# Two cross attentions rewritten around smaller key groups and paired TensorE rows, with the softmax denominators of the first taken from sums of two chunks that GpSimd adds

## What was changed

Both attentions are rewritten. Keys are prepared in groups of 512, two groups ahead of the units, over batch borders too, and go to a key stack with four slots; the loops over units are written out instead of being hardware loops. The second attention takes the transposed context that the first left in SBUF. One unit's scores are four matmuls on 64 rows and 256 columns instead of two on 128 rows and 512 columns. Values are read with 8 or 9 columns a head straight from their tile, so GpSimd's copies are gone; in the second attention the ninth column of ones gives the denominators, as one of the 32 did before. In the first, GpSimd adds the exponentials of two successive chunks, and TensorE sums that sum instead of each of the two; the ring of exponentials has eight slots there. The output of a batch is transposed before it is divided by the denominators.

```diff
-                kstack = sb("kstack", [P, 2, RT, S2], F16)
-                v = sb("v", [P, 2, NCH, D])
-                v_ring = sb("v_ring", [P, 2, H, 32])
...
+                kstack = sb("kstack", [P, SLOTS, RT, GK], F16)
+                v = sb("v", [P, SLOTS, CPG, H, DH + 1])
...
-                e_ring = sb("e_ring", [P, 4, 8, P])
...
+                RING = 8 if masked else 4
+                e_ring = sb("e_ring", [P, RING, 2, 2, 2, P])
...
+                        def stack_keys(m):
...
+                    def sum_pairs(pool, b):
+                        for pair in range(b * NU // 2, (b + 1) * NU // 2):
+                            n = pair // 2 * 4 + pair % 2
+                            pool.wait_ge(exp_out, n + 3)
+                            if pair >= 4:
+                                pool.wait_ge(mixed_out, n - 5)
+                            nc.gpsimd.tensor_tensor(
+                                e_sum[:, pair % 4, :, :, :, :].rearrange("p i r j t -> p (i r j t)"),
+                                e_ring[:, n % RING, :, :, :, :].rearrange("p i r j t -> p (i r j t)"),
+                                e_ring[:, (n + 2) % RING, :, :, :, :].rearrange("p i r j t -> p (i r j t)"),
...
+                                nc.gpsimd.tensor_copy(mask_bf[:], mask_i[:, b % 2, :]).then_inc(mask_bf_out, 1)
...
-                        def score(b, n, c, hf):
...
+                        def score(n):
+                            m, hf = n // UPG, n % 2
...
+                            if n >= 2:
+                                pe.wait_ge(exp_out, t["exp_out"] + n - 1)
                             for rr in range(2):
                                 r = 2 * hf + rr
-                                last = nc.tensor.matmul(
-                                    bank[r][:], cols(kstack[:, b % 2, r, :], c, P),
-                                    q_blocks[:, b % 2, r, :, :].rearrange("p j t -> p (j t)"), start=True,
-                                    stop=True)
+                                for i in range(2):
+                                    rows = slice(64 * i, 64 * i + 64)
+                                    last = nc.tensor.matmul(
+                                        bank[2 * hf + i][:, 256 * rr:256 * rr + 256],
+                                        kstack[rows, m % SLOTS, r, chunk * P:(chunk + 1) * P],
+                                        q_pairs[rows, n // NU % 2, r, :, :].rearrange("p j t -> p (j t)"), start=True,
+                                        stop=True)
...
-                            hf = k % 2
...
+                        def mix(n):
+                            m, hf, k, b = n // UPG, n % 2, n % 4, n // NU
...
+                            pair = n // 4 * 2 + hf
...
+                            if masked:
+                                if chunk % 2:
+                                    pe.wait_ge(sums_out, pair + 1)
+                                    for c in range(4):
+                                        nc.tensor.matmul(acc[32 * c:32 * c + DH + 1, 2 * hf * P:(2 * hf + 2) * P],
+                                                         den_col[:], e_sum[:, pair % 4, c // 2, :, c % 2, :],
+                                                         start=False, stop=False, skip_group_check=True)
+                                pe.wait_ge(weighted_out, t["weighted_out"] + n + 1)
+                            else:
+                                pe.wait_ge(exp_out, t["exp_out"] + n + 1)
+                            wide = DH if masked else DH + 1
+                            pv_in = g_ring if masked else e_ring
...
-                                    last = nc.tensor.matmul(bank[4][32 * c:32 * c + 32, r * P:(r + 1) * P],
-                                                            v_ring[:, k // 2, 4 * r + c, :], pv_in[:, k, 4 * rr + c, :],
-                                                            start=False, stop=False, skip_group_check=True)
-                            if masked:
-                                for c in range(4):
-                                    last = nc.tensor.matmul(
-                                        bank[5][32 * c:32 * c + 32, 2 * hf * P:(2 * hf + 2) * P], ones32[:],
...
-                        def spread_queries(b):
...
-                            for j in range(4):
-                                last = nc.scalar.activation(q_blocks[:, b % 2, :, j, :], q_parts[:], ACT.Copy,
-                                                            scale=quarter_rows[:, j:j + 1])
-                            last.then_inc(q_blocks_out, 1)
...
+                        def queries_join(b):
...
+                            for i in range(2):
+                                nc.vector.scalar_tensor_tensor(
+                                    out=q_pairs[:, b % 2, :, i, :], in0=q_hi[:], scalar=hi_sign[:, i:i + 1],
+                                    in1=q_low[:, i, :, :], op0=ALU.mult, op1=ALU.add).then_inc(q_pairs_out, 1)
...
+                        def exponentials(n):
...
+                                act.wait_ge(key_bias_out, t["key_bias_out"] + 2 * (b + 1))
+                            if masked and n >= RING:
+                                act.wait_ge(weighted_out, n - RING + 1)
+                                act.wait_ge(sums_out, (n - RING) // 4 * 2 + n % 2 + 1)
+                            if n >= RING:
...
+                        def weigh(n):
...
+                            dve.wait_ge(exp_out, t["exp_out"] + n + 1)
+                            if n >= 4:
+                                dve.wait_ge(mixed_out, t["mixed_out"] + n - 3)
+                            nc.vector.tensor_tensor(
+                                g_ring[:, k, :, :, :, :].rearrange("p i r j t -> p (i r j) t"),
+                                e_ring[:, n % RING, :, :, :, :].rearrange("p i r j t -> p (i r j) t"),
+                                bcast(gpT[:, m % SLOTS, n % UPG // 2, :], 1, 8), ALU.mult).then_inc(weighted_out, 1)
```

More of the change, by code:

```diff
@@ L97, in perceiver_kernel @@
         x_moved = sem("x_moved")
[L99 to L153, removed]
@@ new lines, in perceiver_kernel, with constants_dve @@
+        low_rows_ready = sem("low_rows_ready")
+        def constants_dve(dve):
+            nc.vector.memset(minus_half[:], -0.5).then_inc(const_ready, 1)
+            nc.vector.memset(zero_bf[:], 0.0).then_inc(const_ready, 1)
+            nc.vector.memset(ones32[:], 1.0).then_inc(const_ready, 1)
+            nc.vector.memset(ones_bf[:], 1.0).then_inc(const_ready, 1)
+            nc.vector.memset(den_col[:], 0.0).then_inc(const_ready, 1)
+            dve.wait_ge(const_ready, 5)
+            nc.vector.memset(den_col[:, DH:DH + 1], 1.0).then_inc(const_ready, 1)
+            dve.wait_ge(pool_const_ready, 2)
+            in_pairs = ident[:].rearrange("p (i j k two) -> p i j k two", i=2, j=2, two=2)
+            for j in range(2):
+                nc.vector.tensor_reduce(low_rows[:, j:j + 1], in_pairs[:, :, j, :, 1], AX_XY,
+                                        ALU.add).then_inc(low_rows_ready, 1)
+                nc.vector.tensor_reduce(pair_rows[:, j:j + 1], in_pairs[:, :, j, :, :], AX_XYZ,
+                                        ALU.add).then_inc(low_rows_ready, 1)
+            dve.wait_ge(low_rows_ready, 4)
+            nc.vector.scalar_tensor_tensor(out=hi_sign[:], in0=low_rows[:], scalar=-2.0, in1=pair_rows[:], op0=ALU.mult,
+                                           op1=ALU.add).then_inc(low_rows_ready, 1)
+            dve.wait_ge(low_rows_ready, 5)
@@ L158, in perceiver_kernel, with layer_norm_stats, layer_norm_pool, layer_norm_rows @@
         norms = []
+        def layer_norm_stats(dve, k):
+            dve.wait_ge(x_moved, 16)
+            for b in range(B):
+                nc.vector.bn_stats(bn[:, b, :], x[:, b, :]).then_inc(ln_stats, 1)
+            dve.wait_ge(ln_stats, (2 * k + 1) * B)
+            for b in range(B):
+                nc.vector.bn_aggr(mv[:, b, :], bn[:, b, :]).then_inc(ln_stats, 1)
+            dve.wait_ge(ln_stats, (2 * k + 2) * B)
+            nc.vector.tensor_scalar(var_eps[:], mv[:, :, 1], EPS, None, ALU.add).then_inc(ln_var_ready, 1)
+        def layer_norm_pool(pool, k):
+            pool.wait_ge(const_ready, 1)
+            pool.wait_ge(ln_var_ready, k + 1)
+            nc.gpsimd.tensor_tensor(rstd[:], var_eps[:], minus_half[:], ALU.pow).then_inc(ln_rstd_ready, 1)
+        def layer_norm_rows(dve, k):
+            dve.wait_ge(ln_rstd_ready, k + 1)
+            for b in range(B):
+                nc.vector.tensor_scalar(xn[:, b, :], x[:, b, :], mv[:, b, 0:1], rstd[:, b:b + 1],
+                                        ALU.subtract, ALU.mult).then_inc(xn_ready, 1)
+        def layer_norm_pe(pe, k):
+            for b in range(B):
+                pe.wait_ge(xn_ready, k * B + b + 1)
+                last = nc.tensor.transpose(bank[0][:, b * P:(b + 1) * P], xn[:, b, :], ident[:])
+            last.then_inc(xn_transposed, 1)
```

(171 more changed lines are left out.)

908 lines of the change are left out of this document (396 added, 512 removed).

## What the kernel has to compute

```python
        q = _split_heads(query @ wq_k + wq_b, H)
        k = _split_heads(key_in @ wk_k + wk_b, H)
        v = _split_heads(value @ wv_k + wv_b, H)
        logits = jnp.einsum('bhqd,bhkd->bhqk', q, k) / jnp.sqrt(jnp.asarray(dh, q.dtype))
        neg = (1.0 - mask.astype(q.dtype)) * -1000000000.0
        logits = logits + neg[:, None, :, :]
        attn = jax.nn.softmax(logits, axis=-1)
        attn = attn * group_prob[:, None, :, :]
        out = jnp.einsum('bhqk,bhkd->bhqd', attn, v)
        out = out.transpose(0, 2, 1, 3).reshape(query.shape[0], -1, H * dh)
        return out @ wo_k + wo_b
...
        scores = jnp.einsum('bhqd,bhkd->bhqk', q, k) / jnp.sqrt(jnp.float32(HD))
        probs = jax.nn.softmax(scores, axis=-1)
        ctx = jnp.einsum('bhqk,bhkd->bhqd', probs, v)
        return ctx.transpose(0, 2, 1, 3).reshape(hidden_states.shape[0], -1, NH * HD)
...
    x = x + _L0_xattn_ref(_layernorm(x, axis=-1), ctx_1024, ctx_1024, fside_BxSxS2_0, mask_BxSxS2_ik1, L0_xattn_wq_k, L0_xattn_wq_b, L0_xattn_wk_k, L0_xattn_wk_b, L0_xattn_wv_k, L0_xattn_wv_b, L0_xattn_wo_k, L0_xattn_wo_b)
    x = x + _L0_attn_ref(_layernorm(x, axis=-1), L0_attn_Wq, L0_attn_Wk, L0_attn_Wv, L0_attn_Wg, L0_attn_bg, L0_attn_Wdl, L0_attn_Lparam, L0_attn_Wo, L0_attn_ln_g, L0_attn_ln_b)
    x = x + _L0_ffn_ref(_layernorm(x, axis=-1), L0_ffn_Wg, L0_ffn_W1, L0_ffn_b1, L0_ffn_A1, L0_ffn_B1, L0_ffn_W2, L0_ffn_b2, L0_ffn_A2, L0_ffn_B2, L0_ffn_W3, L0_ffn_b3, L0_ffn_A3, L0_ffn_B3)
    x = x + _L1_xattn_ref(_layernorm(x, axis=-1), ctx_1024, L1_xattn_Wq, L1_xattn_bq, L1_xattn_Wk, L1_xattn_bk, L1_xattn_Wv, L1_xattn_bv)
    x = x + _L1_attn_ref(_layernorm(x, axis=-1), L1_attn_weight_qkv, L1_attn_out_w, L1_attn_out_b)
    x = x + _L1_ffn_ref(_layernorm(x, axis=-1), L1_ffn_gate_w, L1_ffn_Wg, L1_ffn_Wu, L1_ffn_Wd)
    return x
```

## The kernel as it stood

| what | value |
| --- | --- |
| time, median of 3 (lowest to highest) | 874.87 us (873.79 to 876.13) |
| profiled execution: its time, its span | 875.58 us, 873.9 us |
| busy over the span: PE, DVE, ACT, POOL | 720.3, 380.0, 413.3, 92.3 us |
| first attention: first exponential, start of the next layer norm | 48.91 us, 314.55 us |
| second attention: inputs transposed, first exponential, last mixing, x written | 550, 578.22, 761.5, 774.4 us |
| PE busy in 60 to 160 us, in 590 to 660 us | 98.32 of 100 us, 68.94 of 70 us |
| ACT busy in the same two stretches | 69.81 us, 58.01 us |
| DVE busy in the same two stretches | 77.03 us, 14.62 us |

### One profiled run, no edit

How to read it: one execution, slowest core, us unless ns; L and a number is a source line. 1 busy time by engine, 2 the same in 40 slices (tenths; PEclk the granted TensorE clock), 3 DMA queues, 4 the chain that set the end, 5 groups by cost and what they waited for, 6 DMA issues and landing times. The chain is left out here.

```text
span 873.9 us, 18795 instructions
## 1 busy us (share of the span) xinstructions
PE 720.3 (82%) x7412; PEld 413.9 (47%) x7412; DVE 380.0 (43%) x608; ACT 413.3 (47%) x511; POOL 92.3 (11%) x165
## 2 busy tenths in 40 slices
PE   3689999999999727970899998679999999825398
PEld 2445545545544414660566555445454544413265
DVE  2367877977978912231400045421214140333134
ACT  1356777766767305410110122358888888602121
POOL 3102311212123000000000000101010101000000
PEclk9789999999999959995755599699999999966599
DMA  5453342331310032207000000363333232000400
GB/s 168 131 124 109 98 101 95 97 87 62 90 45 1 2 109 96 97 1 172 1 0 1 0 1 1 91 144 98 98 92 81 63 82 51 1 16 0 145 1 12
DMA packets 53158, 58.15 MB, mean 67 GB/s; under 512 B 9032, under 2 KB 35552, under 8 KB 52576
## 3 DMA queue, kind: packets, MB, share of 16 engines
q1 hardware_dynamic: 53088, 57.17, 24.2%
HBM read 46.34 MB, written 10.81 MB: 65 GB/s over the span
## 5 line engine op out<-in xcount | busy, mean ns | idle before, releaser
L1053 DVE TENSOR_TENSOR xa_g_ring<-xa_e_ring,xa_gpT 128x1024 f32<-128x1024 f32 x128 | 158.1, 1242 | 48.4 <-ACT xa_e_ring L946 46.0
L946 ACT ACTIVATE xa_e_ring<-banks,xa_key_bias 128x1024 f32<-128x1024 f32 x128 | 142.5, 1114 | 40.3 <-PE banks L782 39.4
L782 PE MATMUL banks<-xa_q_blocks,xa_kstack 128*128 128x512 f16 x512 | 155.1, 386 | 4.6 <-issue 2.6
L946 ACT ACTIVATE xa_e_ring<-banks 128x1024 f32<-128x1024 f32 x128 | 129.4, 1021 | 19.8 <-PE banks L782 14.5
L684 POOL COPY xa_v_ring<-xa_v 128x128 f32 x128 | 69.1, 541 | 382.6 <-PE banks L801 194.9
L796 PE MATMUL banks<-xa_g_ring,xa_v_ring 128*32 128x128 f32 x2048 | 83.3, 280 | 5.8 <-DVE xa_g_ring L1053 4.5
L796 PE MATMUL banks<-xa_e_ring,xa_v_ring 128*32 128x128 f32 x2048 | 82.3, 279 | 0.0
L801 PE MATMUL banks<-xa_e_ring,ones 128*32 128x256 f32 x1024 | 79.8, 381 | 0.0
L796 PEld LDWEIGHTS banks<-xa_g_ring,xa_v_ring 128*32 128x32 f32 x2048 | 49.1, 109 | 60.7 <-issue 53.1
L796 PEld LDWEIGHTS banks<-xa_e_ring,xa_v_ring 128*32 128x32 f32 x2048 | 48.2, 109 | 53.4 <-issue 50.5
L782 PEld LDWEIGHTS banks<-xa_q_blocks,xa_kstack 128*128 (+1 forms) x512 | 35.5, 98 | 75.4 <-issue 70.1
(11 more groups left out here) (282 smaller groups left out, 855.4 us busy)
## 6 DMA issues: line engine op xcount, KB each, us to landing
xa_kstack<-k_scratch SPq DMA_DIRECT2D x64, 256.0 KB, 5.4
xa_ctx_rows<-in_ctx_dram SPq DMA_DIRECT2D x32, 256.0 KB, 3.5
k_scratch<-xa_k SPq DMA_DIRECT2D x32, 256.0 KB, 2.3
xa_mask_i<-in_mask_BxSxS_ik_dram SPq DMA_DIRECT2D x4, 1024.0 KB, 6.0
xa_gp<-in_fside_BxSxS_dram SPq DMA_DIRECT2D x16, 256.0 KB, 3.4
ret_lam_scratch<-ret_lam SPq DMA_DIRECT2D x4, 512.0 KB, 4.0
ret_lamw<-ret_lam_scratch SPq DMA_DIRECT2D x4, 512.0 KB, 5.0
ffn_w<-in_L_ffn_W_dram SPq DMA_DIRECT2D x1, 1024.0 KB
```

The source lines that it names most:

```text
L782: last = nc.tensor.matmul(bank[r][:], cols(kstack[:, b % 2, r, :], c, P), q_blocks[:, b % 2, r, :, :].rearrange("p j t -> p (j t)"), start ...
L946: nc.scalar.activation(e_ring[:, k, :, :].rearrange("p (r c) t -> p r (c t)", r=2), banks[:, 2 * (k % 2):2 * (k % 2) + 2, :], ACT.Exp, bia ...
L1053: nc.vector.tensor_tensor(g_ring[:, k, :, :], e_ring[:, k, :, :], bcast(weights, 1, 8), ALU.mult).then_inc(weighted_out, 1)
```

## A guess before measuring

TensorE was taken to bound both attentions before; afterwards VectorE and GpSimd in turn would pace the first. From 874.9 us, -50 in the second attention and +40 in the first gave about 863 us, range 800 to 898.

## On the chip

Change in run time: +0.62%.

The median is 880.64 us (877.93 to 884.26) against 874.67 us (873.33 to 877.0) for the kernel before, run beside it: ratio 1.0062, 95% interval 1.0042 to 1.0082. The kernel is slower by 0.6%, just beyond the noise, and so little because a large gain and a large loss nearly cancel.

| stretch | before, us | after, us | difference |
| --- | --- | --- | --- |
| first attention: start to first exponential | 48.9 | 22.6 | -26.3 |
| its 128 units | 251.0 | 342.9 | +91.9 |
| its end, to the next layer norm | 14.6 | 12.1 | -2.5 |
| the stages between (not changed) | 230.6 | 229.4 | -1.2 |
| second attention: start to first exponential | 33.1 | 17.0 | -16.1 |

A forecast was written before the change was run, and what follows sets the result against it.

The forecast's parts named there:

- the two exclude each other: First attention: GpSimd and VectorE's weighing shut each other out; a cast takes 2.88 us instead of 1.89 when meeting one.
- The size of an add: First attention: GpSimd's add of two 1024-element tiles taken as 2.3 us, between a 0.95 us lower bound and 2.9.
- The step that failed: First attention's units: 64 pairs at 4.8 us in turn, casts and key and value work, about 326 us against 252: +74.
- The other two terms: First attention's units: weighings and GpSimd's work in turn, 312 us; half of VectorE's key and value work, some 14 us.
- The earlier start: First attention, before the first exponential: the earlier start gives back 28 us.
- The shorter end: First attention, after its units: the shorter tail gives back 6 us.
- The second attention: Whole second attention: -50 us, from units at about 1.23 us (26 us less), earlier start (18) and shorter tail (6).
- The start: Second attention: starting after two key groups instead of four, without context transposes, gives some 18 us.
- the end: Second attention, after its units: the shorter tail gives 6 us.
- The named way to slower: Row halves do not run side by side, second attention keeps 1.43 us a unit, TensorE's clock drops in first: 895 us.
- The other part of it: First attention: TensorE, idle a third of the time, is granted a lower clock; part of the 895 us case.
- The sum: Whole kernel: 874.9 - 50 + 40, about 863 us; chances 0.60 faster, 0.07 within 0.3%, 0.33 slower.

## Review

### Why the prediction was wrong, point by point

The prediction was 863 us, 12 us faster than before, as the sum of -50 us in the second attention and +40 us in the first. The kernel took 880.64 us against 874.67.

**The main cause of the outcome.** GpSimd's 64 adds and VectorE's 128 weighings by `group_prob` in the first attention shut each other out. Without the adds, with TensorE summing every unit itself and all else as changed, the kernel took 771.57 us. With the adds replaced by fills as long, under the same waits but reading nothing, it took 784.95 us, and a weighing fell from 2.0 to 1.24 us. With the adds kept but their sums used four units later, so that TensorE waited for GpSimd hardly at all, it took 869.26 us. It is therefore what GpSimd reads while VectorE reads two tiles, and for 11 us at most the lateness of the sums, that turns a gain of 103 us into a loss of 6. That the two exclude each other had been read rightly from the trace before, where a mask cast of 1.89 us took 2.88 us beside a weighing, and the weighing behind it 2.68 us instead of 1.23. The cast also speaks for the reading as the cause and not the arithmetic, which a fill leaves out too: it reads a tile and adds nothing. The Trainium skill (SBUF — State Buffer, section "Who interferes with whom") says that "A DVE instruction with two SBUF inputs contends with a GpSimd instruction that reads SBUF", not with one that only writes; the fills and the adds here agree with both halves, 1.24 and 2.0 us a weighing.

**The size of an add was right.** It was put at 2.3 us, with 0.95 us as the lower bound, 1.9 us if each input costs a pass and 2.9 us with a start like that of a two-input instruction on four elements; undisturbed it took 2.34 us. The Trainium skill (GPSIMD Engine Reference, section "3.1 Elementwise — side-by-side cycle accounting") gives 4497 ns for 2048 elements, by estimate 2.25 us for 1024, and the trace bears that out within 4%.

**The step that failed: the time in which neither engine works was put at nothing.** The units of the first attention were forecast at 326 us, 74 more than before, and took 342.9, 91.9 more. The forecast added 64 turns of two weighings and an add (306 us), three casts (6 us) and half of VectorE's key and value work (some 14 us), as if one of the two engines were always at work. In the kernel after, by the timelines of the two engines laid over each other, neither works in 25.3 of the 342.9 us, and 19.4 of these end with an exponential that VectorE waits for. That is more than the 17 us that the forecast was short of.

The other two terms were off too, and partly cancel. Weighings and GpSimd's work together fill 296.3 us and not 312, since an instruction that waits for the other engine still overlaps the end of it, by 0.14 us in a weighing that took 3.37 us. VectorE's other work takes 21.3 us beside neither instead of 14: of its 29.3 us of key and value work 11.5 ran beside GpSimd's work, 39% and not half.

Why the engines run empty is argued and not shown. TensorE issues scores only two units ahead of the mixing, and eight slots in the ring of exponentials don't change that, so what holds TensorE up also delays the next exponentials: 120.7 us of GpSimd's idle time ended with one. Using the sums four units later, so that TensorE no longer waited for them, left 117.2 us of that, and brought the time in which neither works from 25.3 to 17.8 us and the units to 333. A longer lead of the scores was not tried.

**Query work is held as well.** These rows of the kernel after, between 65 and 300 us, show instructions of VectorE that prepare the queries:

```profile
L1058 DVE SCALAR_TENSOR_TENSOR xa_q_pairs<-xa_q_hi,hi_sign,xa_q_low 128x512 f16<-128x512 f16 x6 | 10.5, 1781 | 0.0
...
L1050 DVE COPY xa_q_live<-xa_q_rows 128x512 f32<-128x512 f32 x2 | 3.0, 1488 | 0.0
```

In the second attention, where GpSimd is idle, the same two instructions took 745 and 418 ns. The first reads two tiles, the second copies one to another; the key and value instructions, which read a PSUM bank and one tile, kept their lengths of 741 and 679 ns.

**The ends of the first attention.** The earlier start was forecast at -28 us and brought -26.3. The shorter end was forecast at -6 and brought -2.5. With the units, +40 became +63.0.

**The second attention was right in kind and a little small.** It was forecast at -50 us and brought -55.0. The units were put at 26 us less and took 31.2 less: the two halves of the rows do run side by side, four matmuls of 64 rows and 256 columns in 0.39 us where two of 128 rows and 512 columns took 0.60. The forecast had 0.3 us for them, yet 1.23 us for the whole unit, which took 1.19; TensorE is still busy for 49.95 us of the 50 between 650 and 700. The Trainium skill (TensorEngine Tiling (Array Packing), section "Theoretical Speedup") allows up to twice for a contraction of 64 rows; the trace shows 1.5 times for the group of four. The start brought 16.1 us of 18, the end 7.7 of 6: the reciprocal of 512 columns, 3.36 us, has become one of 16, 0.26 us, after the transpose.

**The named way to slower** was that the row halves would not run side by side (895 us). It didn't happen. The other part of it, a lower granted clock in the first attention, did: as a mean over its two levels, 1.2 and 2.4 GHz, it was 0.90 instead of 1.00 of 2.4 GHz between 100 and 150 us, where TensorE was busy for 39.3 instead of 48.3 of the 50 us. Without the adds it was 0.99 over the units. Its share of the loss was not isolated; TensorE mostly waited for weighings and sums.

**The sum.** Errors of +23 and -5 us on terms of +40 and -50 make the 18 us between 863 and 880.64, and the sign turned with them. The range of 800 to 898 held the time, and a third of the chances lay on slower: the 0.60 for faster rested on a difference of 10 us between two terms of which one was uncertain by more than that.

### What to carry to other kernels

Before GpSimd is given elementwise work that reads SBUF beside a VectorE that reads two tiles, add the durations of both: they run in turn here, and an idle GpSimd is no free engine. Here 2.34 us of GpSimd work for two units replaced 0.61 us of TensorE work for the same two and cost 109 us; the matmul with ones on TensorE, which held up no weighing, was the better place for the sums although TensorE was then busy for 227.9 of the 233 us of units. A sum of what two engines do in turn is complete only with the time in which both wait: ask who feeds them, and how far ahead that engine runs. Where two forecast terms nearly cancel, the sign is as uncertain as either of them.

### What the runs showed of the hardware that was not expected

GpSimd instructions of like length differ entirely in what they do to VectorE: 2.29 us of fills left the weighings at 1.24 us, 2.34 us of adds made them 2.0. The halting has the form of whole instructions in turn: the middle weighing stays at 1.23 us, the longest are 3.4 us, nearly the sum of a weighing's 1.24 and an add's 2.34 less a short overlap, and most adds are lengthened by about one microsecond.

Narrower weights shorten the loads and not the products: with 9 instead of 32 columns, a weight load of the mixing in the second attention took 90 instead of 110 ns, while the matmul of 128 columns stayed at 273 ns.
